# The gate of a per-sequence expert layer moved into the attention bodies ahead of it

**Profiler page.** One profiled execution on the slowest core, in us unless ns is written; L12 is line 12 of the kernel. 1 busy time (PEld: TensorE's weight loads), 2 busy tenths in 40 slices (PEclk: granted clock), 3 DMA queues, 4 the chain that ended last, 5 costly groups with the idle time before them and its releaser, 6 DMA issues. The chain is left out here.

```text
span 1727.6 us, 34739 instructions
## 1 busy us (share of the span) xinstructions
PE 1424.1 (82%) x9799; PEld 727.2 (42%) x9799; DVE 1155.5 (67%) x3992; ACT 948.2 (55%) x2082; POOL 731.1 (42%) x880
## 2 busy tenths in 40 slices
PE   5688888888867998999995599915889999994996
PEld 2123333233223444444443588802344444442675
DVE  4688888998918889988882111107988998863343
ACT  2177677777744666665653355502656666662442
POOL 5213223232424457776656311066666655421122
PEclk9999999999988999998997799956999999996998
DMA  3643433334313332233300344324333333300331
GB/s 79 173 113 105 124 75 90 102 105 123 74 50 75 75 74 53 65 74 82 84 15 31 101 135 134 115 62 95 79 73 73 88 83 75 76 2 17 107 102 44
DMA packets 92496, 142.52 MB, mean 82 GB/s; under 512 B 15351, under 2 KB 79054, under 8 KB 87438
## 3 DMA queue, kind: packets, MB, share of 16 engines
q1 hardware_dynamic: 84046, 102.04, 25.6%
q0 software_dynamic: 8272, 38.42, 6.7%
HBM read 90.44 MB, written 66.85 MB: 91 GB/s over the span
## 5 line engine op out<-in xcount | busy, mean ns | idle before, releaser
L1015 ACT ACTIVATE work<-bank 128x512 f32<-128x512 f32 (+3 forms) x1536 | 677.5, 492 | 417.6 <-PE bank L1752 408.2
L1737 PE MATMUL bank<-stacks 48*128 48x512 bf16 (+4 forms) x1536 | 476.4, 342 | 81.2 <-DVE row_max L1360 34.8
L1360 DVE CUSTOM_DVE_ANT_0 bank<-bank,mask_q 128x512 f32<-128x512 f32 (+3 forms) x1024 | 480.0, 509 | 90.4 <-PE bank L1737 71.6
L1752 PE MATMUL bank<-stacks 50*128 50x512 bf16 (+4 forms) x1536 | 468.1, 337 | 68.9 <-ACT work L1015 50.2
L1363 DVE TENSOR_REDUCE row_max<-bank 128x1 f32<-128x512 f32 x512 | 324.0, 681 | 59.3 <-PE bank L1737 57.9
L1767 PE MATMUL bank<-work,Vt 128*32 128x512 f32 (+3 forms) x3072 | 334.8, 508 | 12.0 <-ACT av_sb L1021 7.6
L1752 PEld LDWEIGHTS bank<-stacks 128*128 128x128 bf16 (+1 forms) x1536 | 140.0, 100 | 422.4 <-ACT work L1015 323.8
L801 POOL TENSOR_SCALAR_AFFINE_SELECT work<-work 128x512 f32<-128x512 f32 x256 | 162.5, 635 | 300.4 <-ACT work L1015 299.4
L1737 PEld LDWEIGHTS bank<-stacks 112*128 112x128 bf16 (+1 forms) x1536 | 139.4, 98 | 176.1 <-DVE row_max L1360 80.2
L1360 DVE DVE_READ_ACCUMULATOR2_ANT row_max<- 128x1 f32 x1024 | 141.8, 138 | 0.1
L1513 DVE TENSOR_TENSOR work<-bank,qk_f 128x256 f32<-128x256 f32 x39 | 16.6, 425 | 151.0 <-PE bank L1889 151.0
(11 more groups left out here) (228 smaller groups left out, 1737.4 us busy)
## 6 DMA issues: line engine op xcount, KB each, us to landing
stacks<-q_parts_dram SPq DMA_DIRECT2D x48, 384.0 KB, 5.4
stacks<-k_parts_dram SPq DMA_DIRECT2D x48, 384.0 KB, 5.4
work<-in_L_ffn_e_w_dram POOLq DMA_DIRECT2D x39, 256.0 KB, 2.9
q_parts_dram<-q_parts SPq DMA_DIRECT2D x48, 192.0 KB, 2.7
w_sb<-in_L_ffn_e_w_dram SPq DMA_DIRECT2D x32, 256.0 KB, 2.9
q_parts_dram<-q_parts SPq DMA_DIRECT2D x48, 128.0 KB, 2.6
stacks<-shift SPq DMA_DIRECT2D x384, 2.0 KB
k_parts_dram<-k_parts SPq DMA_DIRECT2D x32, 192.0 KB
```

Of the source, the lines that this page charges most:

```text
L1015: act.activation(probs(ph, step)[:, second_head(ph, n), :], bank_k(ph, u)[:, 0:w], ACT.Exp, scale=SCALE).then_inc(s["exp_done"], 1)
L1360: dve.tensor_tensor_reduce(bank_q(ph, v)[:, 0:w], bank_q(ph, v)[:, 0:w], mask_q[:, S - w:S], 1.0, NEG, ALU.add, ALU.max, row_max[:, at:at ...
L1737: pe.matmul(bank_q(ph, v)[:, 0:w], queries[rows_, h // 2, c * P:(c + 1) * P], Ks[q][rows_, h // 2, 0:w], start=True, stop=True).then_inc(s ...
L1752: pe.matmul(bank_k(ph, u)[:, 0:S - lo], Ks[q][rows_, h // 2, c * P:(c + 1) * P], queries[rows_, h // 2, lo:S], start=True, stop=True).then ...
```

**Starting point.**

| | us |
|---|---|
| median of 3 runs | 1740.97 (1728.86 to 1744.89) |
| profiled execution | 1729.16, span 1727.6 |
| busy over the span: PE / DVE / ACT / POOL | 1424.1 / 1155.5 / 948.2 / 731.1 |
| last residual of layer 1 ends | about 1568 |
| first expert matmul of layer 1 starts | 1598.10 |

**Reference program.**

```
h = layernorm(x)*(1+ca) + sa ;  x = x + ga * attention_outer(h)     # 16 heads of 8, not causal
y = layernorm(x)*(1+cb) + sb
for l in 0, 1:                                                        # "layer 0", "layer 1"
    y = y + causal_attention(layernorm(y)*w1 + b1)
    h = layernorm(y)*w2 + b2
    if l == 0: top-2 of 8 experts for each token      (logits = h @ gate_w + gate_b)
    if l == 1: top-2 of 8 experts for each sequence   (logits = h.mean(over 512 tokens) @ gate_w + gate_b)
    y = y + sum over the two experts of weight * (gelu(h @ e_w1 + e_b1) @ e_w2 + e_b2)
x = x + gb * y
```

**Change tried.** Layer 1's sequence gate becomes a part of the bodies. Body i, from i = 10 on, normalises batch i-2 on POOL (steps 0 and 1), transposes it on PE (step 5), and scales and sums it on ACT (step 6). For the first six batches the result goes to a scratch half of `w1_sb` and is spilled to DRAM, to be read back into `hT_all` when that memory is free; the last two go straight there. In body 16, the gate of seven sequences (HEAD = 7) is worked out at steps 7 to 15. The eighth sequence is transposed, scaled and gated between the first four expert passes. SyncE loads the first expert slots once the gate of the seven is there. In layer 0, the rank goes from step 9 to step 11, and what follows it moves by two steps.

```diff
 # SyncE
+            def spill_hidden(b):
+                sp.wait_ge(tok["hT_ready"], Q0 + b + 1)
+                sp.dma_start(hT_dram[b], w1_sb[:, 4 + b % 2, :]).then_inc(seq["hT_spilled"], 16)
+            def load_hidden(batches_):
+                sp.wait_ge(layer[1].s["scores_k"], (2 * NB - 1) * UNITS)
+                for b in range(*batches_):
+                    sp.wait_ge(seq["hT_spilled"], (NB - 2) * 16)
+                    sp.dma_start(hT_all[:, b * S:(b + 1) * S], hT_dram[b]).then_inc(seq["hT_loaded"], 16)
...
-            sp.wait_ge(seq["picked"], 1)
+            sp.wait_ge(tok["finished"], NB)
+            sp.wait_ge(layer[1].s["av_done"], (2 * NB - 1) * STEPS)
             def fill_slots(j):
+                sp.wait_ge(seq["picked"], 2 if isinstance(j, int) and j else 1)
 # POOL
-            SCATTER_STEPS = (12, 13, 14, 15)
-            SCATTER_STEPS_NEXT = (0, 2, 10, 11)
+            SCATTER_STEPS = (13, 14, 15)
+            SCATTER_STEPS_NEXT = (0, 2, 10, 11, 12)
...
+                            if ph is layer[1] and i >= NB + 2 and k < 2:
+                                route_normalise(i - 2, k)
+                            if ph is layer[1] and i == 2 * NB and k == 9:
+                                sequence_gap(0)
-                            if routed_at(ph, i, 1) and k == 15:
+                            if ph is not outer and i >= ph.first_batch + 1 and k == 15:
                                 route_rstd(i - 1)
 # ACT
+            def sequence_affine(b):
+                act.wait_ge(tok["xT_ready"], Q0 + b + 1)
+                if b >= NB - 2:
+                    act.wait_ge(layer[1].s["scores_k"], (2 * NB - 1) * UNITS)
+                dst = w1_sb[:, 4 + b % 2, :] if b < NB - 2 else hT_all[:, b * S:(b + 1) * S]
+                act.activation(dst, MA[:, :], ACT.Identity, bias=cols[:, LN2B + 1:LN2B + 2],
+                               scale=cols[:, LN2W + 1:LN2W + 2], accum_out=hsum[:, b:b + 1]).then_inc(tok["hT_ready"], 1)
...
+                                if n == 1 and k == 6 and ph is layer[1] and i >= NB + 2:
+                                    sequence_affine(i - NB - 2)
 # DVE
+            SEQ_GATE = (8, 12, 15)
...
                             if k == LAG + sel + 2 and prev:
                                 residual(i - 1)
-                            if k == LAG + sel + 3 and routed_at(ph, i, 1):
+                            if k == LAG + sel + 3 and prev and ph is not outer:
                                 route_stats(i - 1)
-                            if k == LAG + sel + 3 and prev and ph is layer[1]:
-                                sequence_stats(i - 1)
+                            if ph is layer[1] and i == 2 * NB and k in SEQ_GATE:
+                                sequence_gate(0, SEQ_GATE.index(k))
 # PE
+                            if ph is layer[1] and i >= NB + 2 and k == 5:
+                                take("A")
+                                route_T(i - 2)
+                                freed["A"] = (tok["hT_ready"], R0 + i - 1)
+                            if ph is layer[1] and i == 2 * NB and k == 7:
+                                take("A")
+                                sequence_logits(0)
+                                freed["A"] = (seq["gate_chain"], 1)
+                            if ph is layer[1] and i == 2 * NB and k == 14:
+                                take("B")
+                                sequence_spread(0)
+                                freed["B"] = (seq["gate_chain"], 8)
...
-                                if k == 9:
+                                if k == 11:
                                     take("A")
                                     route_rank(i - 2)
...
             run1()
-            pe.wait_ge(layer[1].s["residual_done"], 2 * NB)
-            for b in range(NB):
-                pe.wait_ge(seq["xn_ready"], Q0 + b + 1)
-                wait(pe, seq["hT_ready"], Q0 + b - 1 if b > 1 else 0)
-                transposed((MA, MB)[b % 2], seq_xn[b % 2]).then_inc(seq["xT_ready"], 1)
...
                     expert_up(seq, n + NBLK, w1_slot[slot], hT_all[:, bass.ds((j * 2 + slot // 2) * S, S)])
+                    if isinstance(j, int) and n == 1:
+                        take("A")
+                        route_T(2 * NB - 1)
+                        freed["A"] = (tok["hT_ready"], Q0 + NB)
+                    if isinstance(j, int) and n == 2:
+                        take("A")
+                        sequence_logits(1)
+                    if isinstance(j, int) and n == 3:
+                        take("B")
+                        sequence_spread(1)
```

More of the change, by code:

```diff
@@ L228, in adaln_block @@
         blk_row = sb("blk_row", [1, NTAB], I32)
[L229 to L233, removed]
         hsum = sb("hsum", [P, NB])
@@ L252, in adaln_block @@
         k_dram = nc.dram_tensor("k_parts_dram", [2, NPROD, P // 2, S], BF16, kind="Internal").ap()
+        hT_dram = nc.dram_tensor("seq_hidden_input_dram", [NB - 2, P, S], F32, kind="Internal").ap()
         routed = nc.dram_tensor("routed_rows_dram", [ROWS, P], F32, kind="Internal").ap()
@@ L329, in adaln_block @@
         seq = {n: sem(f"s_{n}") for n in (
-            "mv_chain", "aggregated", "rstd_chain", "rstd_ready", "gate_chain",
+            "gate_chain", "hT_spilled", "hT_loaded",
             "both_ready", "both_B", "picked",
@@ L341, in adaln_block @@
         SLOT_DMAS = 4
+        HEAD = NB - 1
         def rows_shifted(ph, g):
@@ L530, in body @@
                         next_ready("spill_q", i, q, cur, nxt)
+                        if ph is layer[1] and NB + 2 <= i < 2 * NB:
+                            spill_hidden(i - NB - 2)
                         if cur:
@@ L537, in body @@
                             shift_rows(ph, i, q, 2)
+                        if ph is layer[1] and i >= 2 * NB - 1:
+                            load_hidden((0, 2) if i < 2 * NB else (2, NB - 2))
                     batches(sp, ph, body)
@@ L603, in _ @@
             fill_slots(0)
-            with sp.Fori(1, NB // 2) as j:
+            with sp.Fori(1, NB // 2 - 1) as j:
                 fill_slots(j)
+            fill_slots(NB // 2 - 1)
         @block.gpsimd
@@ L702, in route_normalise @@
                 if piece == 0:
-                    wait(pool, x_rows_out[b % 2], b // 2 * (16 * 2 * TC) + (0 if b % 2 else FILLED) if b > 1 else 0)
+                    if b < NB:
+                        wait(pool, x_rows_out[b % 2], b // 2 * (16 * 2 * TC) + (0 if b % 2 else FILLED) if b > 1 else 0)
                     wait(pool, tok["xT_ready"], R0 + b - 1 if b > 1 else 0)
-                    pool.tensor_tensor(t, tokens(yr, b), mean_var2[:, :, 0:1].to_broadcast([P, TC, P]), ALU.subtract)\
+                    if b >= NB + 2:
+                        wait(pool, seq["hT_spilled"], (b - NB - 1) * 16)
+                    pool.tensor_tensor(t, tokens(yr, b % NB), mean_var2[:, :, 0:1].to_broadcast([P, TC, P]), ALU.subtract)\
                         .then_inc(tok["rstd_chain"], 1)
@@ L737, in route_scatter, with sequence_gap @@
                     .then_inc(x_rows_out[b % 2], 16)
+            def sequence_gap(m):
+                r = slice(0, (HEAD, 1)[m])
+                wait(pool, seq["gap_ready"], NB + 1 + m)
+                pool.tensor_tensor(gap_exp[r, 0:1], e_const[r, 0:1], gap[r, 0:1], ALU.pow).then_inc(seq["gap_exp"], 1)
             FETCH_STEPS = (0, 1, 2, 9, 10, 11, 14, 15)
-            SCATTER_STEPS = (12, 13, 14, 15)
-            SCATTER_STEPS_NEXT = (0, 2, 10, 11)
+            SCATTER_STEPS = (13, 14, 15)
+            SCATTER_STEPS_NEXT = (0, 2, 10, 11, 12)
             def attention(ph):
@@ L843, in body @@
                                 if k in SCATTER_STEPS:
-                                    route_scatter(i - 2, SCATTER_STEPS.index(k))
-                                    if i == NB:
-                                        route_scatter(i - 2, SCATTER_STEPS.index(k) + 4)
+                                    n = SCATTER_STEPS.index(k)
+                                    for m in range(3 * n, min(3 * n + 3, 2 * TC)) if i == NB else (n,):
+                                        route_scatter(i - 2, m)
                             if routed_at(ph, i, 3) and k in SCATTER_STEPS_NEXT:
-                                route_scatter(i - 3, SCATTER_STEPS_NEXT.index(k) + 4)
+                                route_scatter(i - 3, SCATTER_STEPS_NEXT.index(k) + 3)
                             if k == 2 and cur:
@@ L933, in _ @@
             run1()
[L934 to L941, removed]
+            route_normalise(2 * NB - 1, 0)
+            route_normalise(2 * NB - 1, 1)
+            sequence_gap(1)
             def finish(b):
@@ L1131, in _ @@
             run1()
-            act.wait_ge(layer[1].s["residual_done"], 2 * NB)
-            for b in range(NB):
-                act.wait_ge(seq["xT_ready"], Q0 + b + 1)
```

(84 more changed lines are left out.)

**Outcome.** The kernel now needs 0.82% less time.

Over 15 runs of each kernel the median went from 1737.19 to 1724.68 us: ratio 0.9918, 95% interval [0.9899, 0.9937], so about 14 us less (0.0082 of 1737.19 is 14.2; the two medians themselves are 12.5 us apart). The forecast was 1726 us, and a sum of -14 to -15 us.

The account below looks back on a forecast made before the run. Where the change acts first, only latency was taken to bound the kernel. Terms -21 + 2 + 2 + 7 - 5 + 1 gave -14 to -15 us, so 1726 us, range 1707 to 1743.

Parts of the forecast that it names:

- The main cause: Between layer 1's last residual and first expert matmul: the 30.2 us serial gate becomes about 9 us, a gain of 21.
- What still stands behind the residual: After layer 1's last residual: weights, spread and the copy of the indices in DVE's order, estimated at 2.5 us.
- The expert passes: The eighth sequence's transpose (1.1 us), logits and spread stand between expert passes, giving back about 2 us.
- The slow first passes: First two expert passes: the clock penalty of 3 us (9.89 us for 16 matmuls) stays, as PE still idles.
- The full bodies of layer 1: Six bodies: a 1.1 us transpose each on busy PE, plus stalls behind longer ACT and POOL queues; 1.2 us each, 7 in all.
- The comparison of layer 0's bodies with layer 1's: Layer 0's bodies, which carry such work, pass 309 matmuls in 43 us against 329; given beside the 1.2 us per body.
- The drained body: It takes up a transpose and the logits chain, costing about 2 us.
- The rank in layer 0: PE's 8.0 us wait for counts should go with the rank two steps later: 5 us gained, less 1 us for scatters in the drain.
- The strongest way to a slower kernel: Late masks and exponentials, 4 us each over six bodies, plus 8 us in the drained body: about 1755 us.

**Why the prediction was right as a sum, and where its steps were not.**

- **The main cause: the serial gate between the last residual and the first expert matmul is closed.** The prediction was 30.2 us down to about 9, a gain of 21. Measured from the start of the last residual to the first expert matmul: 30.9 us before, 9.6 after (9.2 to 9.9 in the five other traces with the new gate), so 21.3 us. With the gate moved and the rank left where it was, the kernel is already at 0.9947 of before. What still stands behind the residual ahead of the weights' load (weights, last statistics, copy of the indices) was put at 2.5 us and took 2.1.

- **The expert passes.** The last sequence's transpose, logits and spread between the passes were put at 2 us. The stretch from the first expert matmul to the end is 129.5 us before and 132.0 after: 2.5 us. The slow first passes stayed, as forecast: 9.89 us at a mean granted clock of 0.72 before, 10.08 us at 0.70 after, for 16 matmuls of which 8 take 3.44 us a little later, at full clock.

- **The full bodies of layer 1: the step that failed, in mechanism and in size.** The prediction had 1.2 us in each of six bodies, 7 in all, for a transpose on a full PE and for longer ACT and POOL queues. The layer's residuals span 307.8 us before and 318.2 to 319.6 in the three traces that have all of the new work where the change puts it, so 11 us more, and nearly all of it (9 to 10.5 us) lies in the first three distances from one residual to the next. The transposes and the scaling are hidden: with only POOL's two normalising operations shrunk to 8 of 128 features, the residuals span 307.3 us. What costs is that POOL reads SBUF in the very steps in which DVE adds the token experts' rows to `yr`, with two inputs in SBUF; a third POOL operation, the bias, which used to follow the adding, now falls into it as well. The 24 DVE operations of these bodies then take 20.5 us for 10.1, and PE's waits for row maxima go from 5.0 to 10.1 us. PE's granted clock also falls for some us in each of the three bodies (to 0.50 in the last of them), but it did so before in two of the three, and a second trace of the changed kernel is as slow (153.6 us for the three distances) at the mean clock of before, 0.96. With POOL's operations whole but issued one or two steps earlier, the three distances are 143.7 us for 153.7, and the kernel took 1715.33 us (0.9863 of before). The comparison of layer 0's bodies with layer 1's, on which the 1.2 us leaned, couldn't show this, since layer 0 adds no expert rows. Two things stay open: in a fourth body POOL's normalising also meets the adding and costs nothing (46.4 us before and after), and whether POOL's fetches, which are issued just ahead of it in the three slow bodies alone, have a part in this was not tested.

- **The drained body** (the last one, which finishes the last batch). 2 us were forecast for its transpose and logits. The last distance between residuals is 32.9 us before, 33.3 and 32.8 in the two traces of the changed kernel: at most 0.4 us. Why it is so little was not tested; the engines wait for each other there.

- **The rank in layer 0: the net was right, both parts were too small.** PE's 8.0 us of waits were taken as 5 us of gain, less 1 us in the drain. With the rank two steps later the wait for the counts is gone, and the residuals of layer 0 came 6.4 to 10.4 us closer together (333.5 us before, 323.1 to 327.1 with the new rank). In the drain 3.9 to 4.7 us of it are lost: POOL, the last engine there, issues 11 scatters in a row for 10, at about 1.26 us each, and starts the row 2.7 to 3.4 us ahead of the last residual for 6.0 before. From layer 0's first residual to POOL's last deviation the net is 340.8 us with the old rank (two traces) and 335.3 with the new (six traces): 5.5 us, where 4 were forecast. By the time of the whole kernel the rank alone isn't resolved (0.9992, interval 0.9962 to 1.0022).

- **The sum.** -21.3 for the gap, +2.5 in the expert passes, +11 in layer 1's bodies with the drained one, -5.5 in layer 0 gives -13.3 us, and the ratio says -14.2. That the forecast of -14 to -15 hit is in part luck: 7 + 2 us for the full and the drained bodies, put there for other reasons, stood for 11, and -4 us in layer 0 for -5.5. The forecast time of 1726 us also started from a median of 1740.97 over 3 runs, where 15 runs gave 1737.19. The strongest way to a slower kernel was named as 4 us lost in each of six bodies, by late masks and late exponentials. Three of the six bodies did lose about 3.5 us each, but not in that way: neither PE nor ACT has a wait for POOL in them (in a second trace, PE has 3.2 us, and the bodies are no longer for it).

**What to carry to other kernels.**

When work is moved off a serial tail into a busy loop, sum the load on each engine, and also look at what runs beside it step by step: here two POOL operations of 1.05 us cost over 3 us in a body beside DVE operations with two SBUF inputs, and next to nothing one or two steps earlier. Look too at what the new work pushes back: the bias behind it fell into the adding. If an operation's mean rises in some steps only (420 to 854 ns), look for the other engine's operation that ends just before it. And when waits vanish on one engine, follow the gain to the engine that ends the stage: 4 of some 9 us were lost there in POOL's queue of scatters. And compare the granted clock of two traces before you blame it: it was 0.96 in a trace with the cost and in one without it.

**What the runs showed of the hardware that was not expected.**

- A DVE `scalar_tensor_tensor` of 128x128 float32 with both tensors in SBUF takes 0.34 us alone and 1.36 to 1.73 us beside a POOL `tensor_tensor` of 128x512; it ends 0.16 us after POOL's operation, and the profile counts the blocked time as DVE's busy time. DVE looked full (5.00 of 5 us) when it was held up. One took 2.01 us (from 1277.29): it was held by POOL's operation and by the mask right behind it, and ended 0.16 us after the mask (1279.14).
- In these cases DVE's record starts 0.14 to 0.61 us ahead of that of the POOL `tensor_tensor`, and DVE waits all the same, while POOL's operation keeps its 1.05 us. Each time POOL was still issuing a fetch when DVE's record started. An adding operation that starts inside a POOL operation pays only the rest of it (0.80 us, started 0.38 us into one of 1.04 us).
- In two windows of 5 us in which PE was busy for 3.34 and 3.66 us, the granted clock was 1.00 and then 0.72, and it was 0.50 from 1388 to 1394; a 512-column score matmul took 0.63 us for 0.38. By the mean clock this isn't what made the three bodies longer: 153.6 us at 0.96, for 143.2 us at 0.96 in the kernel before.
